# Two engine queues reordered in a 30-step normalise-and-multiply loop: statistics behind the shift on VectorE, silu between the norms and tanh on ScalarE

## The edit

On DVE a slot was: statistics n+3, rest (`v_low`) n+1, aggregation work, sum n+5, shift n+3. It becomes: rest n+1, aggregation work, shift n+3, statistics n+4, sum n+5. On ACT a slot was: silu n+3, copy n+1, norms n+2, copies of `XB`, tanh n+5. It becomes: copy n+1, norms n+2, copies of `XB`, silu n+4, tanh n+5. The preparation ahead of the loop does one silu and one set of statistics more. No operation is added or taken away; PE and POOL keep their orders.

```diff
@@ scalar, preparation
                 if s == START_STEP + 4:
                     silu(2, 2)
+                if s == START_STEP + 5:
+                    silu(3, 3)
@@ scalar, f_trip
-                    if not (last and s + 3 >= SLOTS):
-                        silu(n + 3, (s + 3) % QUADS)
                     if xx and s == B_TAIL:
                         g_sums(t * 2 + (EARLY_G - 1))
...
                     if g and s == A_TAIL + 1:
                         xb_copy(xb_use(t, 3), False)
+                    if not (last and s + 4 >= SLOTS):
+                        silu(n + 4, (s + 4) % QUADS)
                     if end and s + QUADS >= SLOTS:
@@ vector, preparation
-                for n in range(3):
+                for n in range(4):
                     if s == START_STEP + 3 + n:
                         f_stats(n, n)
+                for n in range(3):
                     if s == START_SHIFT + n:
                         f_shift(n, n)
@@ vector, f_trip
-                    if not (last and s + 3 >= SLOTS):
-                        f_stats(n + 3, (s + 3) % QUADS)
                     if not (last and s + 1 >= SLOTS):
                         f_low(n + 1, 1 - b)
...
+                    if not (last and s + 3 >= SLOTS):
+                        f_shift(n + 3, (s + 3) % QUADS)
+                    if not (last and s + 4 >= SLOTS):
+                        f_stats(n + 4, (s + 4) % QUADS)
                     if end and s + QUADS >= SLOTS:
                         f_end(n, q, b, r)
...
                     else:
                         f_sum(n + QUADS, q, product(b))
-                    if not (last and s + 3 >= SLOTS):
-                        f_shift(n + 3, (s + 3) % QUADS)
```

## What the kernel has to compute

```python
def step(h, _):
    h = h + 0.01 * jnp.tanh(h)
    h = h * jax.nn.sigmoid(h)                 # silu
    h = _layernorm(h, ln_w, ln_b)
    h = jnp.einsum('bsc,dc->bsd', h, W) + b
    return (h, None)
x, _ = jax.lax.scan(step, x, None, length=N_ITERS)        # 30 steps
...
x = x + _L0_ffn_ref(_layernorm(x, axis=-1)[None], ...)[0]
```

## The kernel as it stood

| | |
|---|---|
| median of 3 runs | 4295.8 us (4293.29 to 4296.77) |
| the profiled execution | 4294.67 us, span 4292.6 us, mean granted clock 0.994 |
| busy share of the span | PE 94%, DVE 90%, ACT 82%, POOL 75% |
| chain that ended last, by engine | PE 75%, DVE 17%, ACT 4% |
| ACT, mean of one | `v_high` L735 1004 ns; norm of one tile L727 594 ns; silu L722 1053 ns; tanh L712 1022 ns |
| DVE, mean of one | statistics of two tiles L1112 704 ns; variance L1117 269 ns; `v_low` L1148 1190 ns; sum L1135 1219 ns |
| idle before | DVE sum L1135: 216.8 us, of which 211.1 by tanh L712; PE transposes L1370: 113.1 us, 109.0 by `v_low` L1148 |
| copies of `XB` in rounds 1 to 4 | four in a trip of 15 units, each waits for transposes that PE does after the slot's 24 matmuls |

### One profiled run, no edit

One profiled execution on the slowest core, in us unless ns is written; L12 is line 12 of the kernel. 1 busy time (PEld: TensorE's weight loads), 2 busy tenths in 40 slices (PEclk: granted clock), 3 DMA queues, 4 the chain that ended last, 5 costly groups with the idle time before them and its releaser, 6 DMA issues.

```text
span 4292.6 us, 84932 instructions
## 1 busy us (share of the span) xinstructions
PE 4034.9 (94%) x29620; PEld 3724.1 (87%) x29620; DVE 3844.7 (90%) x7400; ACT 3527.1 (82%) x5191; POOL 3232.3 (75%) x3713
## 2 busy tenths in 40 slices
PE   0999979999999999999999999999999998888888
PEld 0667759999999999999999999999999998888888
DVE  5788759999999999999999999999999999888888
ACT  4333249999998999999899999989999999888887
POOL 3777678888888888888888888888888884444444
PEclk9999989999999999999999999999999999999999
DMA  8655342222223222222322222232222222000000
GB/s 291 162 157 149 96 121 80 79 76 79 82 74 102 79 80 76 80 79 76 102 79 80 76 79 80 75 103 79 80 75 81 80 75 65 1 1 1 1 1 25
DMA packets 219601, 349.45 MB, mean 81 GB/s; under 512 B 77882, under 2 KB 155603, under 8 KB 219187
## 3 DMA queue, kind: packets, MB, share of 16 engines
q0 software_dynamic: 82496, 224.47, 17.8%
q1 hardware_dynamic: 120653, 87.06, 7.5%
q10 hardware_dynamic: 16038, 32.49, 2.4%
HBM read 304.96 MB, written 38.91 MB: 80 GB/s over the span
## 4 chain that ended last, share of the span: by engine, by line
PE 75%; DVE 17%; ACT 4%; DMA 1%; POOL 1%; issue 1%; ACTq 0%; DVEq 0%; SPq 0%; POOLq 0%
PE MM L1378 39%; PE AGG L1286 13%; PE TR L1370 12%; DVE st L1112 5%; DVE T L1135 4%; DVE v_low L1148 4%; PE MM L1328 4%; PE XB L1298 3%; ACT T L712 3%; PE TR L1286 1%; PE MM L1335 1%; PE XB L1292 1%; DVE ve L1117 1%; POOL gat_even L519 1%; DVE hot L1025 1%
## 5 line engine op out<-in xcount | busy, mean ns | idle before, releaser
L519 POOL DMA_INDIRECT gat_even<-xn_d,src_cur x1513 | 1517.0, 1003 | 400.1 <-issue 340.9
L1378 PE MATMUL MM<-w_high,v_high 128*125 128x256 f32 x6000 | 1745.6, 291 | 0.0
L1378 PE MATMUL MM<-w_high,v_low 128*125 128x256 f32 x6000 | 1683.5, 281 | 0.0
L1378 PE MATMUL MM<-w_low,v_high 128*125 128x256 f32 x6000 | 1679.5, 280 | 0.0
L727 ACT ACTIVATE T<-T,sh,rs 125x256 f32<-125x256 f32 x2102 | 1109.5, 594 | 22.7 <-DVE sh L1122 22.2
L1378 PEld LDWEIGHTS MM<-w_high,v_high 128*125 128x125 f32 x6000 | 1115.4, 186 | 0.0
L1378 PEld LDWEIGHTS MM<-w_low,v_high 128*125 128x125 f32 x6000 | 1115.2, 186 | 0.0
L1378 PEld LDWEIGHTS MM<-w_high,v_low 128*125 128x125 f32 x6000 | 1112.1, 185 | 0.0
L1135 DVE SCALAR_TENSOR_TENSOR T<-T,MM 125x1024 f32<-125x1024 f32 x725 | 883.6, 1219 | 216.8 <-ACT T L712 211.1
L1112 DVE BATCH_NORM_STATS2 st<-T 125x6 f32<-125x512 f32 x1500 | 992.7, 704 | 0.2 <-ACT T L722 0.2
L502 POOL TENSOR_TENSOR rs<-ve,minus_half 125x4 f32<-125x4 f32 x755 | 789.1, 1045 | 163.9 <-DVE ve L1117 157.0
(11 more groups left out here) (181 smaller groups left out, 2576.1 us busy)
## 6 DMA issues: line engine op xcount, KB each, us to landing
gat_even<-xn_d,src_cur POOLq DMA_INDIRECT x1513, 2.8
a_x<-in_x SPq DMA_DIRECT2D x24, 512.0 KB, 6.9
xn_d<-a_x ACTq DMA_DIRECT2D x24, 512.0 KB, 5.8
x_cur<-x_d SPq DMA_DIRECT2D x25, 448.0 KB
out_rows<-x_cur SPq DMA_DIRECT2D x25, 448.0 KB
a_x<-xn_d ACTq DMA_DIRECT2D x20, 512.0 KB, 3.9
g_x<-in_x SPq DMA_DIRECT2D x80, 125.0 KB
x_n<-xn_d SPq DMA_DIRECT2D x80, 125.0 KB
```

The source lines that it names most:

```text
L519: pool.indirect_dma_start(gat[gathered_in(j)][c][:], None, xn_d, bass.IndirectOffsetOnAxis(ap=src_cur[j % 2][:, c:c + 1], axis=0)).then_in ...
L1378: last = mm(MM[b][0:R, t // 2, t % 2 * D:(t % 2 + 1) * D], rows_, w, start=k == 0, stop=k == len(products) - 1)
```

## Measured

The edit saved 1.3% of the run time.

The changed kernel takes 4240.5 us (median of 4 runs, 4235.5 to 4242.9) against 4295.6 us (4 runs): a ratio of 0.9871, 95% interval 0.986 to 0.9883, so 55 us or 1.3% less. The forecast was 4220 us in a range of 4190 to 4255.

What follows compares the result with a forecast made beforehand. TensorE was taken to bound rounds 1 to 4, a two-unit loop the last round (4.45 to 4.0 us a unit). 4295.8 - 68 (last round) - 8 (rounds 1 to 4) = 4220 us, range 4190 to 4255.

Steps and rivals of the forecast that it cites:

- The new limit of the last round: Last round: longest new loop 8.0 us over two units, 4.0 a unit from 4.45; 150 units give 68 us.
- the old loop less 1.49 us: Last round: v_low right behind the sum takes 1.49 us off the loop, leaving 7.41 us for two units.
- the step that failed: Rounds 1 to 4: v_low comes sooner, silu waits for copies of XB; a few microseconds won, 8 in the sum.
- The strongest way to the other side: Rounds 1 to 4: VectorE stands still one silu, 1.05 us, in 160 slots: adds 168 us, about 4388; slower 0.05.
- A rival that fell: Rounds 1 to 4, silu-ahead run's forecast: loss is the shift waiting for GpSimd, so no change, 4240 us; no chance given.

## Afterwards

### Why the prediction was right, and where it was off

**The main cause.** In the last round of the loop, where TensorE has no aggregation work to fill its time, the old queue order of VectorE put shift, statistics and variance, 1.49 us of other units' work, between the sum and `v_low`. Both lie on the loop matmuls, tanh, sum, `v_low`, transposes, matmuls, which took 8.90 us for two units. The change took them out from between, and the last round fell from 688.7 to 618.9 us (4.45 to 3.98 us a unit): 69.8 us of gain, from which 18.2 us of loss in rounds 1 to 4 have to be taken. With the statistics and variance alone put back behind the sum, the last round took 686.5 us and the kernel 4338.1 us. The loop that held it there was not the old one, but one of the same length that also runs through sum, statistics and `v_low`: it goes on by the transposes and ScalarE's copy, norms, silu and tanh back to the sum, 8.87 us for two units. So that run shows what the statistics cost at that place, and not that the old loop alone came back.

**The new limit of the last round: right.** The prediction did not stop at the old loop less 1.49 us (3.71 us a unit) and looked for the loops that the new order closes. It named copy, two norms, silu, statistics, variance, sum, `v_low`, transposes, at 8.0 us for two units and 4.0 each, and so 68 us of gain. The chain of the changed kernel shows just this loop at 7.96 us. With one of the two norms left out the unit fell to 3.77 us and the chain was TensorE's alone, so the norms were indeed on it.

**Rounds 1 to 4: the step that failed.** The prediction expected about 8 us of gain there, since `v_low` would come sooner, and held that silu behind the copies of `XB` would be absorbed. It was not: 18.2 us were lost in the profiled execution, a miss of 26 us, which makes up all of the 20 us between forecast and result. The 18.2 us have a margin: two kernels with the same code in rounds 1 to 4 ended them up to 8 us sooner, so by these the loss is 10 to 18 us. The changed kernel's chain shows how (start, length, what):

```profile
1560.17 2.84 PE MM L1381 x24
1563.01 0.23 PE XB L1295 x2
...
1563.26 0.38 ACT xb_t L679
1563.64 0.95 ACT T L722
...
1564.62 1.34 DVE st L1114 x2
...
1566.15 1.12 DVE T L1137
1567.27 1.11 DVE v_low L1150
```

The copy of `XB` waits for transposes that TensorE does after its 24 matmuls; silu waits behind the copy, and with it the statistics, the sum and `v_low`. VectorE is busy 1128 of 1200 us in this stage, so it recovers slowly. The variance too takes longer there, 199.2 us in all from 620 to 3600 us against 175.6 before and 185.6 with silu moved as below; the last section shows what holds it, and how much of the loss is its own was not measured. With only silu moved ahead of those copies the kernel took 4215.3 us: rounds 1 to 4 became 20 to 28 us shorter than in the changed kernel and 10.1 us shorter than before, which is the few microseconds that the prediction had hoped for. The strongest way to the other side that it named was this very mechanism, priced at 168 us if nothing absorbed it; an eighth to a sixth of that (20 to 28 us) came.

**A rival that fell.** In the changed kernel the shift waits 24 us for GpSimd's power, which it never did before. With silu moved ahead of the copies this wait remained (32 us), the time still fell by 25 us and rounds 1 to 4 became shorter than before, so it was not what they had lost by.

**Why the pieces of the order go together.** With the shift alone put back behind the sum the kernel took 4737.8 us: the norms wait for the shift, silu stands behind the norms, the statistics wait for silu and the sum stands behind them, a loop over a single unit of 5.60 us in the traced stretch. With silu alone put back behind tanh it took 4455.6 us: matmuls, tanh, silu, statistics, sum, `v_low`, transposes is a loop of 9.78 us for two units. Each is slower than the kernel before (4296 us), so VectorE's new order needs ScalarE's. ScalarE's new order beside VectorE's old one was not run.

### What to carry to other kernels

An in-order queue puts whatever stands between two instructions of a loop onto the loop, even when it belongs to other units: where the chain passes through work that no dependency asks for, move that work, and then list the loops that the new order closes, each with its length divided by the units it spans; the longest is the least that a unit can take. Here it was a close forecast twice (4.0 us for 3.98, 4.41 for 4.43, the second by another loop of that length) and too low once (4.87 for 5.1). Do this for every stage and every engine that was reordered, and ask of each instruction that is moved behind a wait who is now held up by it. A single move out of a set that works together can be much worse than all of them or none.

### What the runs showed of the hardware

A small instruction of VectorE can be held by GpSimd. The variance (125 x 4) takes 170 ns in the last round of the changed kernel, with two norms of GpSimd done before it begins; with three norms on GpSimd each of the 123 variances from 3700 to 4200 us took 451 to 477 ns and ended 0.02 to 0.03 us behind the end of a norm on GpSimd, and 39 us of expected time went: 26 us of gain became 13 us of loss. With ScalarE's norm left out and GpSimd's two kept it was 170 ns again. The kernel as a whole shows the same, beside other work of GpSimd too: of the 755 variances of the changed kernel 266 had no instruction of GpSimd beside them and none of these took over 173 ns, while 257 of the other 489 took over 250 ns, up to 1571. Large instructions that overlap GpSimd's norms did not grow alike: the statistics beside the three norms took 1.32 us for two, as elsewhere. The Trainium skill, GPSIMD Engine Reference, section Specifications, says that GpSimd's SBUF interfaces are shared with VectorE, with contention for VectorE instructions in a 2-port mode or with two SBUF inputs. The trace agrees that there is a conflict; that the variance runs in such a mode no run here shows.

TensorE's clock can fall when it waits for longer. With only VectorE's new order TensorE was busy 586.7 of 740 us of the last round (79%), in waits for `v_low` of up to 2.4 us, and the granted clock there was 0.94 to 0.98 as a mean: full (2.4 GHz) for most of the time and half (1.2 GHz) for some 75 of the round's 782 us. A group of 24 matmuls that elsewhere takes 2.85 us took up to 3.71 us in the chain. The round ran at 5.1 us a unit where the loop at full clock is 4.89; how much of the difference is the clock was not measured by itself. In the kernel before, busy 86% in waits of at most 1.5 us, the clock in that round was 1.00. The busy share alone does not tell the two apart: with the shift alone put back TensorE was busy 522.3 of 650 us of the last round (80%), in waits of at most 1.2 us, and the clock was 1.00.
